# Expert rows and numbers read into SyncE's registers once per pair, rows requested two pairs ahead, another static order

## The chip, the cores and the metric

One Trainium2 chip, one of its cores. The metric is the device time of one execution in microseconds (us), the median of three executions. The engines are named as in the profile: PE is TensorE's matmul, PEld its weight load, DVE is VectorE, ACT is ScalarE, POOL is GpSimd, SP is SyncE, whose queue issues nearly all DMAs.

## What is computed

64 sequences of 128 rows by 128 features pass four layers; a context of 77 rows for each sequence gives the keys and values of four cross-attentions. Cut to what matters:

```python
x = L0(x, ctx)   # x += rope self-attention (causal); x += cross-attention; x += gelu MLP (512 wide)
x = L1(x, ctx)   # x += self-attention; x += cross-attention; x += mixture of 8 experts, 2 per row:
                 #   h = LN(x); vals, idx = top_k(h @ router, 2); gates = softmax(vals)
                 #   x += sum_k gates[k] * (gelu(h @ fc1[idx[k]] + b1) @ fc2[idx[k]] + b2)
x = L2(x, ctx)   # x += Mamba-2 block (conv, decay, scan, gate); x += cross-attention (8 heads)
x = L3(x, ctx)   # LN(x + cross-attention(x, ctx, mask))
```

## The kernel before, in words

The 64 sequences are cut into 16 parcels of four (NB = 4). Four streams (S = 4) run beside each other, each with one parcel at a time. A parcel's work is split at the mixture of experts. The first half is L0 and the attentions of L1 up to the routing; it ends with a scatter of the parcel's normalised rows into a table in HBM (`sent`), sorted by expert into blocks of 128 rows. The second half begins with a gather of the experts' results (`made`) and runs through L2 and L3. Four parcels, one of each stream, make a group; there are four groups. A stream runs first(0), first(1), second(0), first(2), second(1) and so on (`halves_of`).

The experts' work of a group is a fifth stream (`expert_steps`, line 175). It takes the group's 40 blocks in 20 pairs. Each pair has these steps:

- `fetch`: SP reads the two blocks' row numbers from the table `row_of` into registers (line 1950, one `value_load` for each), waits until PE has turned the pair before (`block_turned`), and asks for 2 x 64 KB of rows into `block_rows` (line 1957). `block_rows` holds one pair.
- `take` (one for each block j): SP reads the block's expert number (line 1964), waits until PE has used the old weights, and asks for the 256 KB up-weights and their bias (lines 1967, 1968).
- `take_down`: SP reads both expert numbers again (line 1974), waits for `down_made` of the pair before, and asks for two down-weights (line 1978) and, after `down_ready`, for their biases (line 1982).
- `block_turn` (PE, line 2148): two transposes of `block_rows`; ACT copies the result to `block_cols`.
- `block_up` (PE, line 2155, once for each j) and gelu on ACT (line 2355).
- `block_down` (PE, line 2164, 16 records in the trace) and the bias on DVE (line 2568).
- `give`: SP reads the row numbers again (line 1985), waits for `down_ready`, and writes both blocks to `made` (line 1989).

A `value_load` is three instructions of SP: a TENSOR_LOAD, a FUSED_REGOPS that computes whether the value lies in its bounds, and a SEQ_ASSERT. Every DMA whose address hangs on a register has one more FUSED_REGOPS and a register MOVE ahead of it. Reading costs eight `value_load`s a pair: two in `fetch`, one in each `take`, two in `take_down`, two in `give`.

Each engine runs its instructions strictly in a static order. A planner (`timetable`, line 492) sets it when the program is built: it plays all five streams through with a cost for each step on each engine (`parts`, line 229), a landing time for each transfer (`LAND`, line 306) and a rule for PE's clock (`WINDOW`, `DROP`, `RISE`, line 300), and takes at each point the step that is ready first, shifted by the stream's progress (`LEAD`, `PHASES`), by a number for each kind of step (`EAGER`, line 640) and by changes to these numbers every 60 us of the plan (`CHANGES`, line 659). In SP's queue the experts' requests stand in one row with the parcels' loads, stores and contexts. Around a pair the kernel before has this order of steps:

```python
for p in range(PAIRS):
    out += [("fetch", g, p + 1)]
    for j in range(2):
        out += [("block_up", g, p, j)] + [("take", g, p + 1, j)]
    out += [("block_turn", g, p + 1)]
    out.append(("block_down", g, p))
    out += [("take_down", g, p + 1)]
    out.append(("give", g, p))
```

## Time and profile before

| what | value |
|---|---|
| median of 3 executions | 3789.1 us (3786.15 to 3790.83) |
| profiled execution, its own time | 3775.96 us |
| span of the profile | 3774.2 us |
| granted TensorE clock, mean | 0.94 of full |
| busy | PE 3214.5 us (85%), DVE 2608.9 (69%), ACT 2159.0 (57%), POOL 1246.0 (33%) |
| the chain that ended last | PE 49%, DVE 19%, SP's queue 9%, ACT 8%, issue 8%, POOL 4%, DMA 3% |
| DMA | 212.93 MB, mean 56 GB/s |

The profiled execution is 1.8 us longer than its span and 13.1 us shorter than the median. Busy times count instructions that compute; SP has none, so it stands only in the chain and in the views of its own queue. The slices of the page show DMA low except in four stretches; these are the four groups' expert stages, from the first request for rows (line 1957) to the last result written (line 1989): 725 to 1031 us, 1404 to 1817, 2251 to 2626 and 3136 to 3391.

### The profile page before, as it was taken

What the parts mean: (1) busy time and instruction counts of PE and PEld (TensorE: products, weight loads), DVE (VectorE), ACT (ScalarE), POOL (GpSimd) and SP (SyncE); (2) the same over time, 40 slices, a digit from 0 to 9 for tenths busy, and PEclk for the clock granted to TensorE, in tenths of its full rate; (3) what the DMA queues carried; (4) which work ended last, traced back from release to release, by engine and by line L of the source; (5) the groups of instructions that cost most, each with busy time, mean ns of one, the idle gap of its engine ahead of it and who ended that gap; (6) DMA issues with size and microseconds to landing.
All of it is one profiled execution on the core that took longest, in us unless ns stands there. A gap on an engine that the chain in (4) does not pass through costs nothing.

```text
span 3774.2 us, 86854 instructions
## 1 busy us (share of the span) xinstructions
PE 3214.5 (85%) x30064; PEld 2303.6 (61%) x30064; DVE 2608.9 (69%) x5408; ACT 2159.0 (57%) x4381; POOL 1246.0 (33%) x1615
## 2 busy tenths in 40 slices
PE   7888889877888978998988887999888887778887
PEld 3566556556655646766665566666565665665565
DVE  7886987743578776575878876566888875426775
ACT  3556455556656546777565555667555655554555
POOL 3122324301153253212245444221335424315442
PEclk9999999988989988999999989999999998887899
DMA  6012200144200014312000023322000003440000
GB/s 272 1 73 102 116 3 14 37 119 109 81 24 5 11 55 113 99 33 66 15 22 22 1 55 107 87 61 60 19 19 25 4 25 107 117 122 24 17 2 13
DMA packets 211914, 212.93 MB, mean 56 GB/s; under 512 B 51808, under 2 KB 155168, under 8 KB 211232
## 3 DMA queue, kind: packets, MB, share of 16 engines
q1 hardware_dynamic: 203296, 190.58, 17.0%
q0 software_dynamic: 8192, 16.79, 1.5%
q8 instruction: 252, 4.13, 0.4%
q14 instruction: 174, 1.43, 0.1%
HBM read 135.98 MB, written 71.30 MB: 55 GB/s over the span
## 4 chain that ended last, share of the span: by engine, by line
PE 49%; DVE 19%; SPq 9%; ACT 8%; issue 8%; POOL 4%; DMA 3%; DVEq 0%; ACTq 0%; POOLq 0%
PE ps L2082 12%; PE ps L2094 6%; PE ps L2072 6%; DVE mx L2464 4%; PE ps L2164 4%; PE ps L2102 3%; DVE pr L2470 3%; ACT pt L2308 2%; PE ps L2067 2%; PE ps L2041 2%; DMA block_rows<-sent 2%; PE ps L2114 2%; PE ps L2119 1%; DVE kx L2470 1%; ACT xh L2264 1%
## 5 line engine op out<-in xcount | busy, mean ns | idle before, releaser
L2308 ACT ACTIVATE pt<-ps 77x512 f32<-77x512 f32 (+1 forms) x1408 | 767.7, 590 | 271.2 <-PE ps L2082 268.7
L2464 DVE TENSOR_REDUCE mx<-ps 128x8 f32<-128x616 f32 (+1 forms) x704 | 671.4, 954 | 283.4 <-PE ps L2072 265.1
L2317 ACT ACTIVATE og<-ps 128x256 f32<-128x256 f32 x704 | 268.3, 383 | 578.0 <-PE ps L2094 574.7
L2721 POOL TENSOR_TENSOR kx<-kT,in_tiles 128x308 f32<-128x308 f32 (+1 forms) x384 | 314.5, 819 | 768.0 <-PE ps L2072 690.5
L2082 PE MATMUL ps<-k_sb,pr 128*77 128x128 f32 (+1 forms) x3776 | 536.0, 285 | 24.7 <-DVE pr L2470 12.3
L2082 PEld LDWEIGHTS ps<-k_sb,pr 128*77 128x77 f32 (+1 forms) x3776 | 424.8, 148 | 129.1 <-issue 70.2
L2094 PE MATMUL ps<-pt,v 77*16 77x128 f32 (+2 forms) x11264 | 451.2, 281 | 28.0 <-ACT pt L2308 14.4
L2470 DVE TENSOR_TENSOR pr<-ps,mx 128x616 f32<-128x616 f32 (+1 forms) x472 | 450.2, 954 | 16.2
L2072 PE MATMUL ps<-kx,qT 32*128 32x308 f32 (+2 forms) x2816 | 362.2, 549 | 50.7 <-ACT pt L2308 20.8
L2094 PEld LDWEIGHTS ps<-pt,v 77*16 77x16 f32 (+2 forms) x11264 | 253.7, 98 | 195.4 <-issue 112.8
L2689 POOL TENSOR_SCALAR dt_p<-mv 128x4 f32<-128x4 f32 (+1 forms) x144 | 35.1, 243 | 975.6 <-DVE mv L2423 973.2
L2082 PE MATMUL ps<-k_sb,kx 128*77 128x128 f32 (+1 forms) x1856 | 270.1, 288 | 15.1 <-DVE kx L2470 9.6
L2102 PE MATMUL ps<-k_sb,og 128*128 128x128 f32 x1408 | 234.0, 286 | 34.8 <-ACT og L2317 29.8
L2102 PEld LDWEIGHTS ps<-k_sb,og 128*128 128x128 f32 x1408 | 156.6, 143 | 160.3 <-issue 61.8
L2082 PEld LDWEIGHTS ps<-k_sb,kx 128*77 128x77 f32 (+1 forms) x1856 | 211.9, 150 | 67.2 <-issue 33.9
L2264 ACT ACTIVATE xh<-x,dt_p,rstd 128x128 f32<-128x128 f32 x448 | 184.2, 484 | 95.4 <-POOL dt_p L2692 94.3
L2470 DVE TENSOR_TENSOR kx<-ps,mx 128x616 f32<-128x616 f32 (+1 forms) x232 | 221.1, 953 | 8.0
L2479 DVE RECIPROCAL rc<-ps 128x16 f32<-128x16 f32 (+1 forms) x384 | 95.6, 249 | 188.8 <-PE ps L2102 178.1
L2072 PEld LDWEIGHTS ps<-kx,qT 32*128 32x128 f32 (+1 forms) x2816 | 125.2, 189 | 156.6 <-issue 116.3
L2355 ACT ACTIVATE block_hid<-ps,b_up 128x128 f32<-128x128 f32 x640 | 179.0, 376 | 60.4 <-PE ps L2155 59.1
L2164 PE MATMUL ps<-w_down,block_hid 128*128 128x128 f32 x1280 | 194.1, 316 | 2.1 <-ACT pt L2308 1.0
L2164 PEld LDWEIGHTS ps<-w_down,block_hid 128*128 128x128 f32 x1280 | 187.0, 232 | 8.2 <-issue 3.4
(207 smaller groups left out, 5396.7 us busy)
## 6 DMA issues: line engine op xcount, KB each, us to landing
w_up<-weights SPq DMA_DIRECT2D x160, 256.0 KB, 2.5
w_down<-weights SPq DMA_DIRECT2D x160, 256.0 KB
sent<-block_hid SPq DMA_DIRECT2D x42, 512.0 KB, 6.7
made<-block_hid SPq DMA_DIRECT2D x42, 512.0 KB, 6.6
block_rows<-sent SPq DMA_DIRECT2D x160, 64.0 KB
b_down<-expert_b SPq DMA_DIRECT2D x160, 64.0 KB
made<-block_out SPq DMA_DIRECT2D x160, 64.0 KB, 2.2
cT<-ctx_cols SPq DMA_DIRECT2D x32, 154.0 KB, 3.5
```

The costliest lines, as they stand in the source:

```text
L2072: i = mm(o, qT[s][r, b * L:(b + 1) * L], spread_keys[s][r, pl.slot(("spread", a, s, b), 2), 0:4 * keys], start=mask is None, stop=True)
L2082: i = tr(p[0:keys, j * L:(j + 1) * L], shifted[s][pl.slot(unit, 3)][:, c:c + keys], ident)
L2094: i = mm(ps[32 * j:32 * j + t.slot, pl.banks[step][0], q * L:(q + 1) * L], heads_of(s, t)[0:keys, n, :], pt[s][0:keys, q, j * L:(j + 1) * ...
L2102: i = tr(p[:, q * L:(q + 1) * L], og[:, s % S, q * L:(q + 1) * L], ident)
L2164: i = mm(p[:, j * D:(j + 1) * D], block_hid[:, j, c * L:(c + 1) * L], w_down[:, j, c * D:(c + 1) * D], start=c == 0, stop=c == FC - 1)
L2264: i = go_act(xh[s][0:m, b, :], src[0:m, b, :], ACT.Identity, scale=rstd[s][0:m, b:b + 1], bias=shift[s][0:m, b:b + 1])
L2308: go_act(pt[s][0:keys, q % 2, :], p[0:keys, :], ACT.Exp, scale=t.scale).then_inc(probsT_ready.sem, 1)
L2317: go_act(og[:, s % S, 2 * h * L:2 * (h + 1) * L], p[:, 0:2 * L], ACT.Copy)\
L2355: i = go_act(block_hid[:, j, c * L:(c + 1) * L], p[:, c * L:(c + 1) * L], ACT.Gelu, bias=b_up[:, q % 2, j, c:c + 1])
L2464: link(v_.tensor_reduce(m, tile, AX.X, ALU.max, negate=True))
L2470: tell(dve, v_.tensor_tensor(dst, tile, m.rearrange("p (c h) -> p c h", c=2).unsqueeze(3).broadcast_to([128, 2, 4, keys]), ALU.add), score ...
L2721: tell(pool, g_.tensor_tensor(spread_keys[s][:, pl.slot(step, 2), 0:4 * keys].rearrange("p (h k) -> p h k", h=4), kT[s][:, b * keys:(b + 1 ...
```

## The change

`fetch` reads both row numbers with one load of two neighbours and keeps the registers in `rows_at`; `give` takes them from there. The first `take` of a pair reads both expert numbers in the same way and keeps them in `experts_at`; the second `take` and `take_down` take them from there. The request for a pair's rows is moved one pair forward: after `block_turn` of pair p+1 comes `fetch` of pair p+2, ahead of `take_down` of pair p+1 and `give` of pair p. Buffers and waits of each step are the same. The planner's costs for SP's steps, two landing times and one clock bound are other numbers, and all its order numbers are new.

```diff
@@ def expert_steps(g)
     out = [("table", g), ("fetch", g, 0), ("take", g, 0, 0), ("take", g, 0, 1), ("take_down", g, 0), ("block_turn", g, 0)]
+    out += [("fetch", g, 1)]
     for p in range(PAIRS):
         more = p + 1 < PAIRS
-        out += [("fetch", g, p + 1)] if more else []
         for j in range(2):
             out += [("block_up", g, p, j)] + ([("take", g, p + 1, j)] if more else [])
         out += [("block_turn", g, p + 1)] if more else []
+        out += [("fetch", g, p + 2)] if p + 2 < PAIRS else []
         out.append(("block_down", g, p))
@@ def parts(step)
-        return [(Y, {"keep": 0.3, "give": 0.6, "take_down": 0.8}[kind])]
-    if kind in ("fetch", "take"):
-        return [(Y, 0.5)]
+        return [(Y, {"keep": 0.3, "give": 1.1, "take_down": 2.2}[kind])]
+    if kind == "fetch":
+        return [(Y, 1.9)]
+    if kind == "take":
+        return [(Y, 1.9 - 0.8 * step[3])]
@@
-WINDOW, DROP, RISE = 3.413, 0.4, 0.85
+WINDOW, DROP, RISE = 3.413, 0.47, 0.85
-LAND = {... "fetch": 2.6, "take": 4.0, "take_down": 4.0, ...}
+LAND = {... "fetch": 2.3, "take": 3.2, "take_down": 3.2, ...}
@@ order numbers (LEAD, PHASES, STAY, EAGER, AHEAD, CHANGES: all replaced)
-LEAD = 2.708
-PHASES = (0.1389, 0.25, 0.5, 0.5906, 0.3674)
+LEAD = 4.9515
+PHASES = (0.1943, 0.25, 0.3744, 0.4275, 0.2653)
@@ sync: fetch
-                    at = [nc.sync.value_load(row_of[0:1, g, n:n + 1], min_val=0, max_val=2 * REGION - L) for n in (2 * p, 2 * p + 1)]
+                    _, at = nc.values_load_multi_w_load_instructions(row_of[0:1, g, 2 * p:2 * p + 2], [mybir.EngineType.SP], min_val=0, max_val=2 * REGION - L)
+                    rows_at[g, p] = at
@@ sync: take
-                    n = 2 * p + j
-                    e = nc.sync.value_load(expert_of[0:1, g, n:n + 1], min_val=0, max_val=NE - 1)
+                    if j == 0:
+                        _, of = nc.values_load_multi_w_load_instructions(expert_of[0:1, g, 2 * p:2 * p + 2], [mybir.EngineType.SP], min_val=0, max_val=NE - 1)
+                        experts_at[g, p] = of
+                    e = experts_at[g, p][j]
@@ sync: take_down
-                    of = [nc.sync.value_load(expert_of[0:1, g, n:n + 1], min_val=0, max_val=NE - 1) for n in (2 * p, 2 * p + 1)]
+                    of = experts_at[g, p]
@@ sync: give
-                    at = [nc.sync.value_load(row_of[0:1, g, n:n + 1], min_val=0, max_val=2 * REGION - L) for n in (2 * p, 2 * p + 1)]
+                    at = rows_at[g, p]
```

In the whole program SP's TENSOR_LOADs go from 640 to 160 and its register instructions (ISA below) from 2240 to 1440; its 1179 DMAs stay. ACT's table loads go from 236 to 246. What the order does at three places:

**SP, the request for rows.** Before, in the first group: the results of a pair are written (L1989), then two loads of row numbers with their register work (ISA), then the next pair's rows (L1957).

```order
L1989 ISA
L1989 DMA made<-block_out 128x128
L1950 TENSOR_LOAD row_of
L1950 ISA x2
L1950 TENSOR_LOAD row_of
L1950 ISA x2
L1957 ISA
L1957 DMA block_rows<-sent 128x128
L1957 ISA
```

In the changed program (its lines are some 345 lower: L1606 is the load of row numbers, L1614 the rows, L1637 and L1641 the down-weights and their biases):

```order
L1606 TENSOR_LOAD row_of
L1606 ISA x4
L1614 ISA
L1614 DMA block_rows<-sent 128x128
L1614 ISA
L1614 DMA block_rows<-sent 128x128
L1637 ISA
L1637 DMA w_down<-weights 128x512
L1637 ISA
L1637 DMA w_down<-weights 128x512
L1641 ISA
L1641 DMA b_down<-expert_b 128x128
```

The rows are now asked for ahead of the down-weights, with one load ahead of them in place of two.

**SP, from a pair's biases to what follows.** Before, the biases of the down step (L1982), two loads, the write of the results:

```order
L1982 ISA
L1982 DMA b_down<-expert_b 128x128
L1985 TENSOR_LOAD row_of
L1985 ISA x2
L1985 TENSOR_LOAD row_of
L1985 ISA x2
L1989 ISA
L1989 DMA made<-block_out 128x128
```

Changed: the write of the results (L1648) follows at once and has no register work of its own; then comes the load of the next expert numbers (L1621) and the next up-weights (L1626).

```order
L1641 ISA
L1641 DMA b_down<-expert_b 128x128
L1648 DMA made<-block_out 128x128 x2
L1621 TENSOR_LOAD expert_of
L1621 ISA x4
L1626 ISA
L1626 DMA w_up<-weights 128x512
```

**PE, the start of the second group's expert stage.** Before, the last rows ahead of the first transpose of expert rows (L2148): turned rows and projections of a first half (L2023 to L2050, L2114), masks and scores (L2067, L2072). The last count of the routing (L2140, L2142) ends 14 rows ahead of that transpose.

```order
L2041 MATMUL ps<-hT,w_sb 128x512
L2043 MATMUL ps<-hT,w_sb 128x512
L2041 MATMUL ps<-hT,w_sb 128x512
L2043 MATMUL ps<-hT,w_sb 128x512
L2050 MATMUL ps<-w_sb,hT 128x128 x4
L2114 MATMUL ps<-w_sb,hT 128x128 x4
L2041 MATMUL ps<-cT,w_sb 128x308
L2043 MATMUL ps<-cT,w_sb 128x308
L2050 MATMUL ps<-w_sb,cT 77x128 x4
L2067 MATMUL ps<-k 128x512 x4
L2072 MATMUL ps<-kx,qT 128x512 x4
L2148 MATMUL ps<-k_sb,block_rows 128x128 x2
```

Changed: the last count (L1799, L1801) ends ten rows ahead of the first transpose (L1807); between them stand a Mamba block's decays (L1863), pairs (L1856), conv (L1841), z (L1837) and rows (L1848). The third and fourth groups begin with the same rows.

```order
L1801 MATMUL ps<-chosen,ones 128x8
L1863 MATMUL ps<-qT,k_sb 128x512
L1863 MATMUL ps<-xh,k_sb 128x512
L1863 MATMUL ps<-qT,k_sb 128x512
L1856 MATMUL ps<-kx 128x128 x4
L1863 MATMUL ps<-xh,k_sb 128x512
L1841 MATMUL ps<-hT,w_sb 128x512
L1837 MATMUL ps<-w_sb,hT 128x256 x4
L1841 MATMUL ps<-hT,w_sb 128x512
L1848 MATMUL ps<-k_sb,kx 128x128 x8
L1807 MATMUL ps<-k_sb,block_rows 128x128 x2
L1814 MATMUL ps<-block_cols,w_up 128x128 x8
```

Over the whole of PE's order, the stages from first transpose of expert rows to last down step hold 229, 396, 450 and 156 rows before, and 399, 707, 711 and 200 in the changed program; the first transpose of the first group is row 769 of 3745 before, and row 594 of 3711 in the changed one. The starts of the first group's four Mamba blocks (L2171) stand at rows 1046, 1089, 1400 and 1424 before, a stretch of 378; in the changed program (L1830) at 1155, 1174, 1197 and 1222, a stretch of 67. From the last group's last down step to the first Mamba start of that group are 36 rows before and 114 in the changed program.

## Rows read from the trace of the kernel before

**Rows 1.** The page: busy time by engine; the chain that ended last.

```profile
PE 3214.5 (85%) x30064; PEld 2303.6 (61%) x30064; DVE 2608.9 (69%) x5408; ACT 2159.0 (57%) x4381; POOL 1246.0 (33%) x1615
...
PE 49%; DVE 19%; SPq 9%; ACT 8%; issue 8%; POOL 4%; DMA 3%; DVEq 0%; ACTq 0%; POOLq 0%
```

**Rows 2.** Stretches: length, busy us by engine (PE PEld DVE ACT POOL), PE clock.

```profile
725.00:1031.00 306.00, 246.50 (x2177) 195.54 (x2177) 131.95 (x250) 192.65 (x403) 46.57 (x69) 0.89 0.37 101
...
1817.00:2251.00 434.00, 377.16 (x3845) 261.33 (x3844) 346.84 (x758) 243.77 (x488) 171.94 (x221) 0.97 0.07 19
3136.00:3391.00 255.00, 188.61 (x1352) 161.09 (x1352) 94.91 (x244) 139.08 (x308) 60.10 (x71) 0.87 0.45 120
3391.00:3500.00 109.00, 88.19 (x623) 58.79 (x616) 72.24 (x179) 46.57 (x88) 56.84 (x66) 0.79 0.12 32
```

**Rows 3.** Waits of PE in the four expert stages: us, times, longest.

```profile
PE ps L2148 <- DMA block_rows<-sent: 51.2, 18, 4.2
...
PE ps L2148 <- DMA block_rows<-sent: 23.5, 9, 4.6
...
PE ps L2148 <- DMA block_rows<-sent: 21.3, 9, 7.3
...
PE ps L2148 <- DMA block_rows<-sent: 53.5, 19, 5.2
...
PE ps L2155 <- DMA b_up<-cols: 3.5, 7, 0.7
```

**Rows 4.** Timeline of SP in the first stage, DMAs only: start, us.

```profile
822.25 0.90 SPq L1957 DMA_DIRECT2D block_rows<-sent  x2
...
833.60 0.90 SPq L1957 DMA_DIRECT2D block_rows<-sent  x2
```

**Rows 5.** Chain of waits, first stage, from results written to rows asked.

```profile
820.59 0.35 SPq L1989
820.98 0.27 SPq L1950
...
821.54 0.26 SPq L1950
...
822.25 0.35 SPq L1957
...
822.79 0.35 SPq L1957
```

**Rows 6.** Line 1950: one TENSOR_LOAD, ns min/median/max, and its count.

```profile
L1950 SPq TENSOR_LOAD <-row_of x160: 260/268/623, 715.9 to 3376.1; - x160
```

**Rows 7.** Timeline of PE in the first stage; idle before, in brackets.

```profile
802.16 1.95 PE L2164 MATMUL ps<-w_down,block_hid 128*128 128x128 f32 x16
...
812.53 0.66 PE L2148 MATMUL ps<-k_sb,block_rows 128*128 128x128 f32 x2 [3.83 <-DMA block_rows<-sent]
812.98 3.62 PE L2164 MATMUL ps<-w_down,block_hid 128*128 128x128 f32 x16
```

**Rows 8.** Line 2164 (down step) by stage: length, PE busy, PEld busy, clock.

```profile
725.00:1031.00 306.00, 51.66 (x320) 49.66 (x320) 0.89 0.37 101
1404.00:1817.00 413.00, 43.90 (x320) 42.08 (x320) 0.95 0.28 76
...
3136.00:3391.00 255.00, 54.53 (x320) 53.08 (x320) 0.87 0.45 120
```

**Rows 9.** Timeline of PE where the second stage begins.

```profile
1388.67 0.19 PE L2140 MATMUL ps<-chosen,upto 128*128 128x40 bf16 x1 [0.75 <-DVE chosen L2514]
...
1404.89 1.38 PE L2067 MATMUL ps<-k 128*128 128x512 bf16 x4 [3.75 <-DVE qT L2443]
...
1408.22 0.69 PE L2148 MATMUL ps<-k_sb,block_rows 128*128 128x128 f32 x2
```

**Rows 10.** Groups by line and form: busy us, mean ns, idle before.

```profile
L2182 PE MATMUL ps<-hT,w_sb 128*128 128x512 f32 x128 | 74.3, 685 | 1.2 <-DVE dt_e L2587 1.2
...
L2204 PE MATMUL ps<-qT,k_sb 128*128 128x512 f32 x64 | 35.6, 640 | 10.4 <-POOL qT L2731 7.2 <-DVE kx L2613 2.2 <-ACT block_cols L2346 0.7
...
L2308 ACT ACT_TABLE_LOAD x86 | 110.3, 1283 | 14.0 <-PE ps L2082 12.7
```

More of the change, by code:

```diff
@@ L747 @@
-    {"block_turn": {A: -0.1077, P: -2.9981}, "clear": {Y: -41.4832}, "context": {Y: -25.9617},
-     "conv": {P: -1.1018}, "count": {V: -0.122}, "decay": {A: 5.2895, P: -1.0672}, "gather": {G: -13.0288},
-     "give": {Y: -3.1042}, "keep": {Y: -6.0254}, "out": {P: 0.2514, V: 0.0235}, "project": {A: 1.3267},
-     "route": {A: -0.6705, V: 18.7674}, "rows": {P: 7.41}, "spread": {G: -1.3381},
-     "step_size": {A: 0.0534, V: 40.5797}, "step_size2": {V: -6.9787}, "take_down": {Y: 3.2662},
-     "turn": {P: 0.8989}, "turn_gate": {A: 17.367, P: 0.6818}, "values": {P: 63.6157, V: 33.1402},
-     "weigh": {G: -22.7739}},
@@ new lines @@
+    {"bias_mlp": {G: 67.5617}, "block_turn": {A: 11.6813}, "combine": {V: -3.5085},
+     "conv": {A: 5.0727, P: 19.8313, V: 47.5497}, "count": {V: 13.2922}, "fetch": {Y: -3.7439},
+     "gate_stats": {G: 5.4216}, "hidden": {A: 20.4334, P: 20.0042}, "keep": {Y: -6.3704}, "load": {Y: 39.9603},
+     "mlp": {V: -1.2927}, "pairs": {P: 15.4378, V: -10.8387}, "reload": {Y: 21.6063}, "route": {A: 20.2794},
+     "rows": {P: 39.4248, V: -18.1022}, "scan": {G: 7.5015}, "step_size": {P: 5.9354}, "step_size2": {V: 35.6837},
+     "store": {G: -36.3347}, "take_down": {Y: -0.8461}, "turn_out": {A: 19.4283},
+     "values": {P: 75.2725, V: 85.0459}, "weigh": {G: -15.128}, "z": {P: 12.9037}},
@@ new lines @@
+    {"bias_mlp": {G: 67.5617}, "block_turn": {A: 11.6813}, "combine": {V: -3.5085},
+     "conv": {A: 5.0727, P: 19.8313, V: 47.5497}, "count": {V: 13.2922}, "fetch": {Y: -3.7439},
+     "gate_stats": {G: 5.4216}, "hidden": {A: 20.4334, P: 20.0042}, "keep": {Y: -6.3704}, "load": {Y: 39.9603},
+     "mlp": {V: -1.2927}, "pairs": {P: 15.4378, V: -10.8387}, "reload": {Y: 21.6063}, "route": {A: 20.2794},
+     "rows": {P: 39.4248, V: -18.1022}, "scan": {G: 7.5015}, "step_size": {P: 5.9354}, "step_size2": {V: 35.6837},
+     "store": {G: -36.3347}, "take_down": {Y: -0.8461}, "turn_out": {A: 19.4283},
+     "values": {P: 75.2725, V: 85.0459}, "weigh": {G: -15.128}, "z": {P: 12.9037}},
@@ new lines @@
+    {"bias_mlp": {G: 67.5617}, "block_turn": {A: 11.6813}, "combine": {V: -3.5085},
+     "conv": {A: 5.0727, P: 19.8313, V: 47.5497}, "count": {V: 13.2922}, "fetch": {Y: -3.7439},
+     "gate_stats": {G: 5.4216}, "hidden": {A: 20.4334, P: 20.0042}, "keep": {Y: -6.3704}, "load": {Y: 39.9603},
+     "mlp": {V: -1.2927}, "pairs": {P: 15.4378, V: -10.8387}, "reload": {Y: 21.6063}, "route": {A: 20.2794},
+     "rows": {P: 39.4248, V: -18.1022}, "scan": {G: 7.5015}, "step_size": {P: 5.9354}, "step_size2": {V: 35.6837},
+     "store": {G: -36.3347}, "take_down": {Y: -0.8461}, "turn_out": {A: 19.4283},
+     "values": {P: 75.2725, V: 85.0459}, "weigh": {G: -15.128}, "z": {P: 12.9037}},
```

1407 lines of the change are left out of this document (523 added, 884 removed).

## The prediction

> **What bounds the kernel now.** I read the page first, then the stretches, then who waits for whom, and last SP's own queue. The page shows PE busy for 85% of the span and no other engine above 69% [rows 1]; so PE paces the kernel, and its idle time is what can be won. The same group shows that 9% of the chain that ended last is SP's queue, an engine that computes nothing. The stretches say where. In one without experts' work, 1817 to 2251 us, PE is idle for 434 - 377 = 57 us, 13%, at a granted clock of 0.97. In the first expert stage it is idle for 60 of 306 us, in the last for 66 of 255, and the clock is 0.89 and 0.87 [rows 2]. Look then for what ended PE's waits there: in all four stages the longest item is line 2148, the transposes of a pair's rows, waiting for the transfer of `block_rows`: 51.2 + 23.5 + 21.3 + 53.5 = 149.5 us in 18 + 9 + 9 + 19 = 55 waits [rows 3]. That is 2.7 us in the mean, at 55 of the 80 pairs.
>
> Why the rows are late stands in SP's queue. From one request for rows to the next are 833.60 - 822.25 = 11.35 us [rows 4]. In the chain SP writes results, loads two row numbers, and asks for the rows, one instruction behind the other, with no wait for an engine [rows 5]. A `value_load` with its check takes 821.54 - 820.98 = 0.56 us, of which the TENSOR_LOAD itself is 0.27 [rows 5, 6]; a request takes 822.79 - 822.25 = 0.54 us [rows 5]. A pair has eight loads (4.5 us) and twelve requests (6.5 us): 11 us, which is all of the 11.35. So in the dense stages SP's queue is the pace, and the rows, asked for last, come last.
>
> **What the change does to it.** *Loads.* Eight loads a pair become two, each of two values. A load of two is not in the trace. At least it costs one load, 0.56 us; at most two, 1.12. I take 0.56 + (0.56 - 0.27) = 0.85: one TENSOR_LOAD, two checks, as the order shows (ISA x4 behind one TENSOR_LOAD). A pair then costs SP 11.35 - 8 x 0.56 + 2 x 0.85 = 8.6 us (8.0 to 9.1); the write of results also loses its register work in the order, which I leave out. Over 20 pairs that is 172 us, against 246 and 189 us of PE work in the two dense stages [rows 2]: SP stops being the pace.
>
> *Rows two pairs ahead.* The request now stands ahead of the down-weights and of the results, and its only wait is for the transposes of the pair before, which PE has done before it starts the down step. Before, it stood behind both. It passes six requests (3.2 us) and the wait for DVE's result, more than the mean wait of 2.7 us. What is queued behind it is delayed by 1.9 us (a load of 0.85, two requests of 0.54): the down-weights. In the order they are not needed before the next two up steps and transposes are done, and PE is not seen waiting for them in any listed group, only for up-biases, 3.5 us in the last stage [rows 3]. So the waits for rows go: 149.5 us; below that lies what stays if only the dense stages improve to the usual idle share (next but one).
>
> *Clock.* After a wait PE runs slower: the same 16 matmuls of a down step take 1.95 us with no wait ahead and 3.62 behind a wait of 3.83 us [rows 7]. That is the step from 2.4 to 1.2 GHz. Line 2164 costs 51.66 and 54.53 us in the dense stages and 43.90 in the second, where the clock is 0.95 [rows 8]: 18.4 us more for that line alone. The upper end is all of PE's work there at the clock of 1817 to 2251: 246.5 x (1 - 0.89/0.97) + 188.6 x (1 - 0.87/0.97) = 40 us [rows 2]. I take 30, since the up steps that follow are slowed as well.
>
> *Given back.* Work that is freed meets the next wait. PE is idle for 13% where no expert stalls it, so I keep 0.87 of 149.5 + 30: 156 us.
>
> *Table loads.* Ten more on ACT, 1283 ns each [rows 10]: 13 us if PE waits for all, nothing if ACT's idle time (43%) hides them. I take 6.
>
> *Starts of the stages.* In the changed order ten rows stand between the last count of the routing and the first transpose of expert rows, in three of the four groups. What must happen meanwhile (slots, scatters, table, request, landing) can be bounded by the same place before: the count starts at 1388.67, the transpose at 1408.22, with 3.75 us of idle in between [rows 9], so at most 19.6 us. The rows in between are four decays at 35.6/32 = 1.11 us and two conv matmuls at 74.3/64 = 1.16, two records each [rows 10], 6.8 us, and by estimate some 4 us of short ones (16 matmuls of about a quarter of that width). PE then stands for up to 8.6 us, three times, less the 3.75 of before: 0 to 22 us. I take 18, since the place is the same.
>
> *The end.* 3391 to 3500 us has PE busy for 81% at a clock of 0.79 [rows 2]: the last results are written and four Mamba blocks start together. The changed order has 114 rows of older work between, in place of 36. At the rate of 1817 to 2251 (0.87 x 0.97 = 0.84, against 0.81 x 0.79 = 0.64) 26 us could go; I take 10, since the blocks still start together later.
>
> *Planner numbers.* They cost nothing to run; what they do is the order above.
>
> **Sum.** -156 + 6 + 18 - 10 = -142 us. The profiled execution (3775.96) gives 3634; the median shown is 13.1 us longer, and the comparison is made with such runs: 3789 - 142 = **3647**.
>
> **A rule against it.** A pair has twelve issuing slices on SP of about 0.35 us, 4.2 us of the 11.35 [rows 4, 5]. The Trainium skill's page Perfetto Trace Analysis, section What "DMA-bound" means, counts an issuing sequencer as the bound where its track is solid DMA slices, and names larger descriptors as what matters. By that rule SP at 37% would not be the bound here, and the time would stay: 3789. The rows show the rest of SP's time taken by loads and register work with no wait; the chain runs through them, so I give this little weight.
>
> **Rivals.** *A. The pair's two loads cost as much as four.* SP then needs 9.1 us a pair. PE's own pace in the dense pairs is 11.35 - 2.7 = 8.65, so 0.45 us is missing at the 18 + 19 dense waits, 17 us, and the slow clock (30) stays; the wait is then for up-weights or their biases, which already show [rows 3]. 3647 + 0.87 x 47 = 3688. For it: the checks are not shared. Against: one TENSOR_LOAD is nearly half the cost, and the new order has thinner expert stages.
>
> *B. SP's loads were hidden.* If only the 4.2 us of issuing slices count in a pair, SP has slack, the rows are late for another reason, and what is saved goes into SP's waits: 3789, no change. For it: PE is idle for only 15% in all [rows 1]. Against: PE's waits end with these rows, and the chain to them has no other wait [rows 3, 5].
>
> *C. Slower: the streams march together.* The changed order has the four Mamba starts of its first group within 67 rows of PE's order; before it was 378. If the stretches behind the last three stage starts run like 3391 to 3500, where this happens now (rate 0.64 in place of 0.84), each us of them loses 0.24 us. The gain of 142 and the 8 us that count are eaten when that lasts for 150/0.24 = 625 us in all; at 250 us for each of the three it costs 180: 3827. Against it: expert blocks, which need PE and ACT and hardly DVE, stand ten rows behind the count in those places, and in 1817 to 2251 DVE is busy for 80% without holding PE below 87% [rows 2].
>
> **Chances.** My forecast 0.76, A 0.12, B 0.04, C 0.08. Low end: all of 149.5 + 40 kept, the end's 26, no stalls at the starts, 3573, and some for expert rows that are spread over 399, 707, 711 and 200 rows of the order in place of 229, 396, 450 and 156: 3560. High end: if only the two dense stages fall to 13% idle (246.5/0.87 and 188.6/0.87 give 283 and 217, 61 us), with 13 and 22 against it, 3763; together with A at 3688 I stop at 3740, which leaves out B, C and the tails, about 2 in 10. About 0.2% (8 us) is what a measurement of this kernel can tell from no change. Faster by more: 0.76 + 0.12 = 0.88; within: 0.04; slower: 0.08.
>
> **What would show it.** Right: PE's wait for `block_rows` under 30 us in all, mostly at the first pair of a group; SP's spacing of requests about 8.6 us or PE's own pace where that is longer; a load of two values at 0.85 us; clock 0.94 or more in the first and last expert stage, and the down steps at 44 us or less in a stage; an idle PE of some 8 us ahead of three stage starts. Wrong: up-weights or biases as PE's longest wait in the stages (A); the waits for rows gone but the same 13% idle grown elsewhere, on DVE or POOL in the Mamba parts (C); SP's queue still the chain with the rows late (B).

## The result, and the profile after

The changed kernel takes **3500.14 us** (median of eight executions, 3493.91 to 3517.12); the kernel before took 3787.78 beside it. The ratio is 0.9245, interval 0.9227 to 0.9262: 288 us faster, twice the 142 of the forecast and outside its range. The profiled execution has a span of 3496.7 us; busy time and the chain that ended last, from its page (against [rows 1]):

```profile
PE 3115.2 (89%) x30064; PEld 2235.2 (64%) x30064; DVE 2612.7 (75%) x5408; ACT 2166.2 (62%) x4391; POOL 1246.8 (36%) x1615
...
PE 56%; DVE 24%; ACT 7%; issue 5%; POOL 3%; DMA 2%; SPq 2%; DVEq 0%; ACTq 0%; POOLq 0%
```

PE does the same 30064 matmuls in 99 us less, and its idle time falls from 3774.2 - 3214.5 = 559.7 to 381.5 us, by 178. SP's queue falls from 9% of the chain to 2%. Who waits for whom on PE (against [rows 3]): engine and line, what was waited for, us, times, longest.

```profile
PE ps L1848 <- ACT kx L2027: 26.3, 7, 8.3
...
PE ps L1814 <- DMA b_up<-cols: 10.5, 14, 2.1
...
PE ps L1807 <- DMA block_rows<-sent: 6.1, 6, 3.0
```

The waits for `block_rows`, 149.5 us before, are 6.1; those for up-biases (`b_up`) grew from 5.0 to 10.5. SP's own queue: a load of two values and the request behind it, from the chain of waits in the first stage (start, us), then the loads of line 1621 by themselves, then the requests for rows in the last stage:

```profile
613.61 0.48 SPq L1621
...
614.12 0.15 SPq L1621
...
614.39 0.15 SPq L1621
...
614.65 0.06 SPq L1626
```

```profile
L1621 SPq TENSOR_LOAD <-expert_of x80: 467/484/711, 585.1 to 3067.0; - x80
```

```profile
2956.15 0.89 SPq L1614 DMA_DIRECT2D block_rows<-sent  x2
...
2965.52 0.86 SPq L1614 DMA_DIRECT2D block_rows<-sent  x2
...
2973.86 1.06 SPq L1614 DMA_DIRECT2D block_rows<-sent  x2
...
2983.32 0.86 SPq L1614 DMA_DIRECT2D block_rows<-sent  x2
```

One load of two with its checks takes 614.65 - 613.61 = 1.04 us, nearly twice one value (0.56): its TENSOR_LOAD alone is 0.48 in place of 0.27 [rows 6]. Requests for rows stand 9.37, 8.34 and 9.46 us apart, 9.06 in the mean. In the pair of 8.34 the view of waits shows no wait of SP, as in the pair of 11.35 before [rows 4]; so SP's own work is about 8.34 us a pair. The longer ones hold waits or slower requests: over the last stage SP waits for PE's down step (us, times, longest):

```profile
SPq L1637 <- PE ps L1823: 15.5, 8, 6.7
```

Stretches of the changed kernel, cut at each group's first request for rows and last result written (length, busy us of PE, PEld, DVE, ACT, POOL, PE clock, DMA share, GB/s) (against [rows 2]); the first, third, fifth and seventh rows are the experts' stages:

```profile
584.00:981.00 397.00, 374.07 (x3727) 275.77 (x3726) 268.86 (x462) 289.53 (x597) 86.18 (x126) 1.00 0.28 76
981.00:1167.00 186.00, 150.56 (x1468) 104.59 (x1468) 155.94 (x391) 104.78 (x213) 90.97 (x117) 0.89 0.14 40
1167.00:1800.00 633.00, 595.02 (x5760) 432.69 (x5761) 464.90 (x916) 421.97 (x852) 206.72 (x267) 0.99 0.20 53
1800.00:2022.00 222.00, 182.47 (x1758) 125.49 (x1757) 186.31 (x434) 125.85 (x253) 104.15 (x135) 0.90 0.12 34
2022.00:2657.00 635.00, 599.69 (x5842) 439.15 (x5843) 472.33 (x929) 422.61 (x855) 208.54 (x270) 0.99 0.19 53
2657.00:2867.00 210.00, 170.96 (x1676) 117.24 (x1675) 178.46 (x421) 121.20 (x246) 101.21 (x131) 0.91 0.12 36
2867.00:3082.00 215.00, 201.13 (x1638) 165.18 (x1638) 129.57 (x306) 160.04 (x336) 84.14 (x91) 0.95 0.50 139
3082.00:3497.00 415.00, 351.82 (x3338) 247.08 (x3330) 295.23 (x685) 217.35 (x428) 178.06 (x214) 0.94 0.06 17
```

The picture is turned over. Before, the dense experts' stages were the worst places (PE idle 60 of 306 us, clock 0.89). Now PE is busy for 94% of each stage at a clock of 0.95 to 1.00, and the worst places are the three stretches between the stages: 81 to 82%, clock 0.89 to 0.91, with DVE at 84 to 85%. Of PE's 381 us of idle time 110 lie in the stages, 114 in these three stretches, 63 behind the last result and the rest ahead of the first request. The stages last 397 + 633 + 635 + 215 = 1880 us, 54% of the span. The down steps of the four stages, line 1823 in the same view (against [rows 8]):

```profile
584.00:981.00 397.00, 39.45 (x320) 37.28 (x320) 1.00 0.28 76
1167.00:1800.00 633.00, 41.50 (x320) 38.97 (x320) 0.99 0.20 53
2022.00:2657.00 635.00, 40.60 (x320) 38.43 (x320) 0.99 0.19 53
2867.00:3082.00 215.00, 40.68 (x320) 38.88 (x320) 0.95 0.50 139
```

And PE where the second stage begins (against [rows 9]):

```profile
1158.20 1.02 PE L1841 MATMUL ps<-hT,w_sb 128*128 128x512 f32 x2
1167.44 1.94 PE L1848 MATMUL ps<-k_sb,kx 128*128 128x128 f32 x8 [8.22 <-ACT kx L2027]
1169.47 0.66 PE L1807 MATMUL ps<-k_sb,block_rows 128*128 128x128 f32 x2
```

PE stands 8.22 us here, but ahead of the Mamba rows (L1848), which wait for ACT's `kx`; the transpose of expert rows behind them does not wait here, and only 0.20 and 0.53 us at the third and fourth stage.

### The profile page after: what moved, and what is told of

Its sections match the earlier page's. It is cut to its first block, busy times and chain, and to the rows that moved or that the text cites. A ratio compares the mean times of both kernels' runs of the same rounds, so it can differ in the third digit from the quotient of the medians.

```text
span 3496.7 us, 85604 instructions
## 1 busy us (share of the span) xinstructions
PE 3115.2 (89%) x30064; PEld 2235.2 (64%) x30064; DVE 2612.7 (75%) x5408; ACT 2166.2 (62%) x4391; POOL 1246.8 (36%) x1615
## 4 chain that ended last, share of the span: by engine, by line
PE 56%; DVE 24%; ACT 7%; issue 5%; POOL 3%; DMA 2%; SPq 2%; DVEq 0%; ACTq 0%; POOLq 0%
PE ps L1741 14%; PE ps L1753 7%; PE ps L1731 7%; DVE mx L2123 5%; PE ps L1761 4%; PE ps L1700 3%; DVE pr L2129 3%; PE ps L1823 3%; PE ps L1726 2%; DVE kx L2272 2%; ACT pt L1967 2%; PE ps L1773 2%; PE ps L1709 2%; PE ps L1814 2%; DVE kx L2129 2%
## 5 line engine op out<-in xcount | busy, mean ns | idle before, releaser
L1741 PE MATMUL ps<-k_sb,pr 128*77 128x128 f32 (+1 forms) x3776 | 525.5, 282 | 41.3 <-DVE pr L2129 31.6
L1741 PEld LDWEIGHTS ps<-k_sb,pr 128*77 128x77 f32 (+1 forms) x3776 | 416.6, 147 | 146.1 <-issue 81.3
L1731 PE MATMUL ps<-kx,qT 32*128 32x308 f32 (+2 forms) x2816 | 357.0, 541 | 23.5 <-ACT pt L1967 12.8
L1741 PE MATMUL ps<-k_sb,kx 128*77 128x128 f32 (+1 forms) x1856 | 259.6, 283 | 26.2 <-DVE kx L2129 19.9
L1741 PEld LDWEIGHTS ps<-k_sb,kx 128*77 128x77 f32 (+1 forms) x1856 | 206.1, 148 | 78.9 <-issue 40.2
L1731 PEld LDWEIGHTS ps<-kx,qT 32*128 32x128 f32 (+1 forms) x2816 | 123.0, 186 | 120.7 <-issue 97.4
L2370 POOL TENSOR_TENSOR x<-x,r_sb 128x512 f32<-128x512 f32 x96 | 123.4, 1285 | 185.1 <-ACT xh L1923 121.3
L1814 PE MATMUL ps<-block_cols,w_up 128*128 128x128 f32 x1280 | 173.2, 285 | 16.5 <-DMA b_up<-cols 10.5
L1814 PEld LDWEIGHTS ps<-block_cols,w_up 128*128 128x128 f32 x1280 | 159.6, 199 | 33.3 <-issue 19.0
```

The source lines that it names most:

```text
L1731: i = mm(o, qT[s][r, b * L:(b + 1) * L], spread_keys[s][r, pl.slot(("spread", a, s, b), 2), 0:4 * keys], start=mask is None, stop=True)
L1741: i = tr(p[0:keys, j * L:(j + 1) * L], shifted[s][pl.slot(unit, 3)][:, c:c + keys], ident)
L1814: i = mm(p[:, c * L:(c + 1) * L], w_up[:, j, c * 128:(c + 1) * 128], block_cols[:, j * L:(j + 1) * L], start=True, stop=True)
```

## The experiments

**What is SP's and what is the order's.** Two theories came first. *Theory S*: SP's two edits give most of the 288 us. *Theory O*: the new order gives most. The change has three parts: **L**, two values by one load and kept; **F**, the rows asked for two pairs ahead; **O**, the new order numbers with the planner's costs. All eight combinations were timed. In the old order, F moves only SP's `fetch` steps, after planning; in the new order it is undone in the same way:

```diff
 # F alone in the old order (class Plan)
+        for g in range(GROUPS):
+            for p in range(2, PAIRS):
+                self.order[Y].remove(("fetch", g, p))
+                self.order[Y].insert(self.order[Y].index(("take_down", g, p - 1)), ("fetch", g, p))
 # F undone in the new order: the same, with
+                self.order[Y].insert(self.order[Y].index(("give", g, p - 2)) + 1, ("fetch", g, p))
 # L undone in the new order (fetch; take, take_down and give alike)
-                    _, at = nc.values_load_multi_w_load_instructions(row_of[0:1, g, 2 * p:2 * p + 2], [mybir.EngineType.SP], min_val=0, max_val=2 * REGION - L)
+                    at = [nc.sync.value_load(row_of[0:1, g, n:n + 1], min_val=0, max_val=2 * REGION - L) for n in (2 * p, 2 * p + 1)]
```

Both of SP's edits in the old order (L, F):

> The kernel before with both SyncE edits (two loads a pair, rows asked for two pairs ahead) and the old order of PE, DVE, ACT and POOL untouched. Theory S (SyncE's relief is the gain): PE's 149.5 us of waits for block_rows go, the slow clock behind them goes too, about 3500 to 3600. Theory O (the order, which spreads the experts' work as filler, is the larger part): the waits go but PE keeps about 13% idle elsewhere and the dense stages keep their lower clock: 3630 to 3680, waits for block_rows under 30 us.

The new order with neither (O):

> The changed kernel's order on all engines with both SyncE edits undone: eight loads a pair, rows asked for behind the results written. Theory S: the pace of SyncE (11.4 us a pair) comes back, waits for block_rows of 100 us and more: 3640 to 3700. Theory O: the experts' pairs stand 20 to 30 us apart in three stages, so SyncE is late only in the last stage and at the dense beginnings: 3530 to 3600, waits for block_rows 30 to 80 us.

The loads alone (L):

> The kernel before with only the loads changed (two a pair, registers kept), rows still asked for behind the results. Both theories: SyncE needs about 8.6 us a pair in place of 11.35, the mean wait of 2.7 us goes where SyncE alone held PE: waits for block_rows 20 to 60 us, time 3650 to 3700. If the loads were hidden: 3780.

The place of the request alone (F):

> The kernel before with only the request for rows moved two pairs ahead, eight loads a pair kept. SyncE stays at 11.35 us a pair, so the late transfer should be another one: waits for block_rows under 30 us, waits for up-weights or biases (line of block_up) 50 us and more in their place, time 3700 to 3770. If only the place of the request counts: 3640 to 3680.

The new order with F (F, O):

> The changed kernel with only the loads undone: eight loads a pair again, rows still asked for two pairs ahead, order as changed. If the loads are worth in this order what they are in the old one (3694 to 3619, 75 us): about 3575, and PE waits for up-weights or biases, 50 us and more. If the wider experts' stages hide SyncE's longer pace except at their dense beginnings and in the last stage: 3520 to 3550.

The new order with L (L, O):

> The changed kernel with only the place of the request undone: two loads a pair, rows asked for behind the results of two pairs before. If the place is worth what it is in the old order (3689 to 3619, 70 us): about 3570, with waits for block_rows of 60 to 90 us. If a wide stage hides a late request: 3515 to 3545 and waits under 40 us.

| parts | us | ratio to before, interval |
|---|---|---|
| none (before) | 3787.8 | 1 |
| L | 3688.8 | 0.9729, 0.9704 to 0.9754 |
| F | 3693.6 | 0.9734, 0.9711 to 0.9758 |
| L, F | 3618.7 | 0.9544, 0.9504 to 0.9583 |
| O | 3664.5 | 0.9658, 0.9638 to 0.9679 |
| L, O | 3623.4 | 0.9575, 0.9543 to 0.9606 |
| F, O | 3547.1 | 0.9382, 0.9350 to 0.9414 |
| L, F, O (the change) | 3500.1 | 0.9245, 0.9227 to 0.9262 |

PE's longest wait for a transfer in four of them, from the view of waits: L, then F (two rows), O, and L with O.

```profile
PE ps L2152 <- DMA block_rows<-sent: 81.1, 43, 5.1
```

```profile
PE ps L2159 <- DMA b_up<-cols: 55.9, 46, 3.5
...
PE ps L2168 <- DMA w_down<-weights: 17.2, 11, 2.9
```

```profile
PE ps L1807 <- DMA block_rows<-sent: 132.3, 35, 10.9
```

```profile
PE ps L1811 <- DMA block_rows<-sent: 97.1, 31, 9.7
```

The medians come from several series, in which the kernel before took 3780 to 3794 us, and the intervals are 0.2 to 0.4% to either side; so a difference of two rows is uncertain by some 14 to 18 us. Read the table in both directions. In the old order L takes off 99 us, F 94, both 169: they mend the same waits, so some 24 are shared. With F alone the rows are on time and the next transfers in SP's queue are late, up-biases and down-weights; with L alone the rows are still late, by less. L's time lies in its range, with more waits left than expected (81 us for 20 to 60); F's lies between its two ranges. The order takes off 123 alone and 119 on top of L and F. So Theory S has 169 of the 288 us, Theory O 119, and neither is the whole; with both edits in the old order the time lies between the two ranges. That the two sums agree does not mean that the parts are independent: on top of L alone the order is worth 65 us, on top of F alone 147. In the new order F is worth more, 117 us alone and 123 with L, and L less, 41 alone and 47 with F. By itself the new order does not shorten the waits for rows much (132 us, in fewer and longer ones, where Theory O had 30 to 80; its time falls into Theory S's range), and still wins. A wide stage does not hide a late request: the new order with L alone missed both its ranges, 3623.4 us with 97 us of waits. One rival stays untested: the new order was planned with SP's new costs and the old one was never planned again with them, so the 119 hold what that is worth as well.

**Is it how wide the experts' stages are?** With both edits in the old order the stages last 241 + 386 + 435 + 197 = 1259 us, 35% of the span; in the changed kernel 54%. Two re-plans were meant to move only that: one number, the experts' entry in the planner's phases, for the first three groups:

```diff
 # the changed kernel: closer
-        key = (t + lead * (work[n][m] + PHASES[n]) - eager...
+        key = (t + lead * (work[n][m] + (0.0 if n == S and step[0] != 'clear' and step[1] < GROUPS - 1 else PHASES[n])) - eager...
 # the old order with L and F: wider, 0.6 in place of 0.0
```

> The changed kernel planned again with one number changed: the experts' phase of the first three groups 0.0 in place of 0.2653, so that their stages hold 253, 437 and 432 rows of PE's order (399, 707 and 711 in the changed kernel, 229, 396 and 450 before); the last stage comes out longer (340 in place of 200), table loads 210 in place of 246. Theory W (the width of the stages, experts' matmuls as filler among the streams, is what the order brought): the time goes back by more than half of the order's 119 us, 3565 to 3630, and PE's idle share rises in the stretches between stages. Theory P (the streams' own order and phases brought it): 3490 to 3530.

> The kernel before with both SyncE edits, planned again with one number changed: the experts' phase of the first three groups 0.6 in place of 0.3674, stages of 303, 632 and 567 rows of PE's order in place of 229, 396 and 450; table loads 265 in place of 236, which can cost up to 37 us. Theory W: 3540 to 3590, PE's idle share below 12%. Theory P: 3610 to 3660.

Measured: 3767.5 us (ratio 0.9955, 0.9938 to 0.9972) and 3955.1 (1.0450, 1.0402 to 1.0498). Every range was missed, and the second run lost where wider stages should have won. The planner rebuilds the whole order when one number moves, so these runs changed far more than the width; they show that the numbers fit one order, and do not tell what width alone is worth.

**Are the experts' matmuls the filler that the new order spreads out?** *Theory W* says yes; *Theory P* says that the streams themselves march better. Here no step moves: of four matmuls of each up and down step, three are left out.

```diff
-                    for c in range(FC):          # up; likewise in down
+                    for c in range(1):
```

> The changed kernel with three quarters of the experts' matmuls left out: of the four matmuls that each up step and each down step does for a block and a row half, only the first is kept. All loads, requests, gelus, biases and the order of the rest stay. In the changed kernel up and down steps cost PE 173.2 + 162.2 = 335 us, so about 250 us of PE work go. Theory W (the new order wins because the experts' matmuls run in the gaps that the four streams leave on PE, over 54% of the run in place of 35%): these matmuls take time that PE would otherwise stand, so little is won by leaving them out, and the slower clock takes some back: 3420 to 3490 us, PE's share inside the experts' stages falling from 94% to below 88%. Theory P (the streams themselves march better in the new order and PE is the pace in the stages): the time falls by nearly all that PE loses, 3250 to 3300 us, the share in the stages staying above 91%.

> The same cut (three quarters of the experts' matmuls left out) in the old order with both of SP's edits, which took 3618.7 us. Here the first and last stage are almost experts' work alone (241 and 197 us), and SP needs about 8.6 us a pair, 172 us for twenty, so they can lose 69 and 25 us at most by SP's pace. Theory W: in these two stages the experts' matmuls are no filler, so they give back 60 to 90 us together, and the two wide stages little: 3500 to 3560 us, that is a larger fall than the changed kernel's. Theory P: all four stages lose what PE loses, as far as SP lets them: 60 to 90 from the dense ones and about 60 each from the wide ones: 3410 to 3440 us.

Measured: **3509.4** (0.9275, 0.9236 to 0.9314) and **3624.1** (0.9580, 0.9538 to 0.9622): nothing is won in either order. The new order fits W's side, a little above its range; the old one fits neither, as its dense stages should have shrunk. The up and down steps of the changed kernel, then of its thin version (groups by line: busy us, mean ns, then idle before), show what was taken out:

```profile
L1814 PE MATMUL ps<-block_cols,w_up 128*128 128x128 f32 x1280 | 173.2, 285 | 16.5 <-DMA b_up<-cols 10.5 <-DVE kx L2272 3.9 <-DVE pr L2285 1.5
L1823 PE MATMUL ps<-w_down,block_hid 128*128 128x128 f32 x1280 | 162.2, 281 | 7.1 <-ACT block_hid L2014 2.7 <-DVE kx L2272 1.6 <-issue 1.4
```

```profile
L1814 PE MATMUL ps<-block_cols,w_up 128*128 128x128 f32 x320 | 72.2, 323 | 47.2 <-DMA b_up<-cols 16.4 <-DVE kx L2272 9.1 <-ACT pt L1967 8.5
...
L1823 PE MATMUL ps<-w_down,block_hid 128*128 128x128 f32 x320 | 53.9, 294 | 7.2 <-ACT block_hid L2014 3.4 <-DVE kx L2272 1.6 <-issue 1.1
```

335.4 - 126.1 = 209 us of the experts' matmul time are gone and the run's time stays. PE's busy time falls by only 121 (3115.2 to 2994.2): the other matmuls took 88 us more. In the thin version's second and last stage PE is busy for 89% and 81% and the clock falls to 0.96 and 0.84, while the stages keep their length:

```profile
1167.00:1802.00 635.00, 562.74 (x5266) 389.05 (x5266) 464.89 (x916) 419.13 (x847) 205.93 (x267) 0.96 0.19 53
...
2872.00:3088.00 216.00, 174.76 (x1160) 128.57 (x1161) 131.36 (x306) 159.48 (x337) 83.98 (x91) 0.84 0.50 138
```

So a PE that the profile shows at 94% is not by that the pace of these stages. The lower clock is part of this result: what the 88 us of slower matmuls cost is not told apart, so the run shows that nothing is won in sum, not that the experts' matmuls are free. The Trainium skill's page Perfetto Trace Analysis, section Identifying the Most-Contended Engine, says that the busy share of matmuls is a poor measure of how close TensorE is to roofline. This run fits that: 94% busy, and 209 us could be taken out without the time following. But since the old order covers them as well (3618.7 to 3624.1), this is no reason why the new one wins.

**Are the experts' other steps the reason?** The next pair leaves out all steps of 19 of each group's 20 pairs, on every engine, and keeps the order of the rest. (Its *Theory S* is not the one above; both of its theories are defined in its expectation.)

```diff
+        experts = ("fetch", "take", "take_down", "block_turn", "block_up", "block_down", "give")
+        self.order = {engine: [step for step in steps if step[0] not in experts or step[2] == 0]
+                      for engine, steps in self.order.items()}
-            return g * PAIRS + p + 1
+            return g + p + 1
 # pair_before (left out here): the pair before is the one of the group before
-                    pool.wait_ge(blocks_given[s // S], 16 * BLOCKS)
+                    pool.wait_ge(blocks_given[s // S], 16 * 2)
```

> The changed kernel with the order of everything else kept, and the experts' steps of 19 of the 20 pairs of each group left out on every engine (requests, transposes, copies, up and down matmuls, gelus, biases, results): the four streams almost alone. The thin run had 209 us of the experts' matmul time taken out and stayed at 3509, so PE's busy share is not what paces these stages. Theory S (the order's 118 us lie in how the four streams' own steps stand to each other): both orders fall by about the same and the difference to the old order stays above 90 us. Theory T (they lie in how the experts' other steps, gelus on ACT, requests on SP and the chain of a pair, stand among the streams' steps; the old order packs twenty pairs into 241 and 197 us): without these steps the difference falls below 50 us. The level by T: DVE's work of the stages at the rate of the stretches between them (270 + 462 + 470 + 129 = 1331 us at 0.82 in place of 1879 us), 3245 us; if the experts' steps other than matmuls are covered too, 3400 to 3500.

> The old order with both of SP's edits (3618.7 us), the same steps of 19 of 20 pairs left out. Theory S: above the new order's time of this call by more than 90 us. Theory T: within 50 us of it. By DVE's work of the stages at a rate of 0.82 (130 + 266 + 300 + 95 = 791 us in place of 1259), 3325 us; if the experts' other steps are covered, 3500 to 3610.

Measured: **3450.3** (0.9133, 0.9105 to 0.9161) and **3536.9** (0.9337, 0.9305 to 0.9370). Nearly all the experts' work is worth 50 us in the new order and 82 in the old. The difference between the orders is 87 us by medians (77 by the ratios), where it was 118 (113): about 70% of it is there with one pair of experts left in each group. By the intervals each of the two differences is uncertain by some 16 us, so the share is a rough one. 87 is just short of the 90 of that pair's Theory S, and above the 50 of T. The two orders did not fall by about the same, as Theory S also had it. Busy time of the new and then the old order without the experts:

```profile
PE 2902.4 (84%) x27480; PEld 1988.4 (58%) x27480; DVE 2583.3 (75%) x5332; ACT 1779.9 (52%) x3561; POOL 1244.7 (36%) x1615
```

```profile
PE 2958.3 (84%) x27480; PEld 2003.6 (57%) x27480; DVE 2576.8 (73%) x5332; ACT 1790.0 (51%) x3565; POOL 1243.7 (35%) x1615
```

The same 27480 matmuls take 56 us less in the new order, and the spans differ by 91 us (3446.1, 3536.8): 35 us of PE's idle time, 56 of PE's busy time.

**What sets the streams' pace?** Is it DVE's feeding (D), PE's work for the streams (E), or chains over several engines (F, here a theory's name)? The maximum ahead of a softmax over half of the keys takes 280 us from DVE; the heads' transposes done twice were meant to give PE 231 us more.

```diff
-                    link(v_.tensor_reduce(m, tile, AX.X, ALU.max, negate=True))
+                    link(v_.tensor_reduce(m, tile[:, :, :, 0:keys // 2], AX.X, ALU.max, negate=True))
 # the other run
-                    for q in range(t.quads):
+                    for q in [*range(t.quads)] * 2:
```

> The changed kernel with the maximum ahead of each softmax taken over half of the keys (part of the computation left out; order and all other work stay). The 704 reduces take 671 us of DVE; by the two forms (799 ns for 616 elements, 1224 for 1024, that is 1.04 ns each) 280 us go. Theory D (the streams' march is set by how DVE is fed: DVE is 84% busy between the experts' stages and 75% in all): 200 us or more of the 280 come off, below 3300. Theory E (PE's work for the streams sets it, the experts' matmuls alone being covered): under 100 come off, above 3400. Theory F (the streams' chains of PE, DVE and ACT set it, no engine by itself): 100 to 200, 3300 to 3400.

> The changed kernel with the 1408 transposes of the heads (231 us of PE, on the streams' chain between two waits) done twice. Theory D: PE has room, under 80 us are added, below 3580. Theory E: 200 us or more are added, above 3700. Theory F: 80 to 200, 3580 to 3700.

> The old order with both of SP's edits (3618.7 us) and the maximum over half of the keys: 280 us of DVE go. If the new order wins because it keeps DVE fed where the old one leaves it idle (DVE 72% busy in place of 75%), less comes off here than in the new order: Theory D 140 to 200, 3420 to 3480. Theory E: under 100, above 3520. Theory F: as much as in the new order, within 30 us.

> The old order with both of SP's edits and the transposes of the heads done twice (234 us of PE more). Theory D: under 80 us are added, below 3700. Theory E: 200 or more, above 3820. Theory F: 80 to 200, 3700 to 3820. If the new order packs PE more tightly, it pays more for them than the old one does.

| run | us | ratio, interval | against the same order |
|---|---|---|---|
| new order, half reduce | 3458.7 | 0.9149, 0.9122 to 0.9175 | -41 of 280 |
| new order, transposes twice | 3609.5 | 0.9537, 0.9508 to 0.9567 | +109 of 158 |
| old order, half reduce | 3564.2 | 0.9420, 0.9394 to 0.9446 | -54 of 280 |
| old order, transposes twice | 3708.0 | 0.9792, 0.9758 to 0.9827 | +89 of 157 |

The last column sets the change of time beside the busy time that was moved. DVE's falls by 277 and 279 us. The transposes' own does not double, as matmuls that follow each other overlap (1408 of 284 ns in the mean are 231 us busy); in the changed kernel, then with the transposes twice:

```profile
L1761 PE MATMUL ps<-k_sb,og 128*128 128x128 f32 x1408 | 231.3, 284 | 34.6 <-ACT og L1976 31.7 <-ACT pt L1967 1.5 <-DVE pr L2129 0.6
```

```profile
L1761 PE MATMUL ps<-k_sb,og 128*128 128x128 f32 x2816 | 389.1, 280 | 33.2 <-ACT og L1976 30.3 <-ACT pt L1967 1.5 <-DVE pr L2129 0.6
```

D falls: of what is taken from DVE 15% come back in the new order and 20% in the old, although DVE is 84% busy between the stages. PE's steps on the streams' chains cost 69% and 57% of the busy time that they really added. The times lie in F's ranges on PE and in E's on DVE, where in the old order F's fits as well; but E asked for 200 us or more on PE, above the 158 and 157 that were added, so its range was out of reach and E is not ruled out. What the runs show is that time on these PE steps weighs about three to five times as much as time on DVE, and that the two orders do not differ in this clear of the noise; the new order is not shown to relieve one resource. The first of these runs is also the fastest of all that keep the experts' work whole. A softmax does not hang on which number is taken off before the exponential, as long as none overflows; half a maximum guards less well, so it is a lead and not a finished version.

## Why the prediction was wrong, step by step

**SP's part: right in size within 13 us, one reading too strong.** The forecast had -156 us for loads and request together; in the old order they gave 3787.8 - 3618.7 = 169. The profiles split it as the forecast did: PE's idle time falls by 559.7 - 449.2 = 110 (forecast 130, which is 0.87 of 149.5), and PE's busy time by 3214.5 - 3166.3 = 48 (forecast 26, from the clock). The clock was underestimated, what is given back too: waits for up-biases, the next request in the queue, are 24.0 us in place of 5.0. The down steps of a stage, 51.66 and 54.53 us in the dense ones [rows 8], cost 39 to 42 everywhere in the changed kernel. One reading was too strong: that SP's queue alone is the pace of the dense stages. The 11.35 us of [rows 4] are one of the shortest spacings there. From 759.57 to 912.97 us the requests stand 12.8 us apart in the mean, and in that stretch SP waits in its turn for PE's down step (us, times, longest):

```profile
SPq L1978 <- PE ps L2164: 16.8, 10, 3.4
```

**A load of two: 1.04 us, not 0.85.** It lies near the upper bound of 1.12, as rival A had it. But SP's own pair is 8.34 us, below the 8.6 of the forecast and not the 9.1 of A. Part of that is the write of results, whose register work the forecast left out: from one write to the next are 0.45 us in place of 0.55. What A made of the load did not come: the clock of the last stage is 0.95, not 0.87. A's wait for up-biases is there, with 10.5 us.

**Starts of the stages: the size was right (8.2 to 8.3 us, three times, forecast up to 8.6), the way to it was not.** It is the Mamba rows that wait for ACT's `kx`, not the transposes for expert rows. ACT waits there for DVE, which works off 23 short instructions for the group's slots and table (1152.80 to 1159.19 us) ahead of the last two parts of the conv. Timeline of DVE, then of ACT, ahead of the second stage:

```profile
1152.80 0.19 DVE L2188 TENSOR_TENSOR place<-ps,taken 128x32 f32<-128x32 f32 x1
...
1159.00 0.19 DVE L2219 TENSOR_TENSOR row_of<-start,valid 1x40 int32<-1x40 f32 x1
...
1161.15 2.30 DVE L2272 SCALAR_TENSOR_TENSOR kx<-ps,c_sb,kx 128x508 f32<-128x508 f32 x3
```

```profile
1163.49 0.63 ACT L2027 ACTIVATE kx<-kx 128x512 f32<-128x512 f32 x1 [5.38 <-DVE kx L2272]
...
1166.66 0.63 ACT L2027 ACTIVATE kx<-kx 128x512 f32<-128x512 f32 x1 [1.57 <-DVE kx L2272]
```

So the table that the forecast named is behind the stall, by way of DVE's order and a Mamba block. No run moved it, so its price in time is not shown; nor is that of the ten table loads (+6).

**The end: -10 forecast; the place changed as forecast, its price is not shown.** In the 109 us behind the last result PE is now busy for 88% at a clock of 0.98, before for 81% at 0.79 [rows 2]:

```profile
3082.00:3191.00 109.00, 95.77 (x958) 65.89 (x950) 76.22 (x181) 61.32 (x124) 49.37 (x62) 0.98 0.10 28
```

From the last result to the end are 415 us in place of 383; more work lies behind it, so the stretch alone does not give the price.

**The failed step: the new order, costed at +6 + 18 - 10 = +14 us, measured -119 on top of SP's edits.** The forecast read the order at the places where it touched SP's queue and the stages' ends, and left nearly all of the 3711 rows of PE's order at no change, without a reason given. The wider stages stood only in the low end, with 13 us (3573 to 3560). The counts in the section on the change told of a re-ordering of the whole program, and a term for it of either sign would have had to reach as far as the 119. What the 119 consist of is settled in part: some 70% are there with nearly all the experts' work left out, and leaving out three quarters of the experts' matmuls wins nothing in either order. Between both edits in the old order and the changed kernel, PE's idle time falls by 449.2 - 381.5 = 68 us and its busy time by 51, over many lines. The transposes of normalised rows, in the changed kernel and then in the old order with both edits (groups by line: busy us, mean ns, then idle before), are the largest single gain among PE's waits, with the scores (L1731, 24 us less) close behind:

```profile
L1682 PE MATMUL ps<-k_sb,xh 128*128 128x128 f32 (+1 forms) x576 | 91.2, 284 | 34.2 <-ACT xh L1923 24.3 <-ACT xh L1921 5.5 <-DVE block_out L2227 1.9
```

```profile
L2031 PE MATMUL ps<-k_sb,xh 128*128 128x128 f32 (+1 forms) x576 | 93.7, 289 | 59.8 <-ACT xh L2272 42.9 <-ACT xh L2270 10.7 <-ACT og L2325 3.0
```

That is 26 us of idle time less. It is a balance and not a cause: the transposes of the scores less their maximum (L1741, L2090 in the old order) wait about as much longer. Their wait for DVE's `pr`, in the changed kernel and then in the old order with both edits (us, times, longest):

```profile
PE ps L1741 <- DVE pr L2129: 31.9, 43, 4.1
```

```profile
PE ps L2090 <- DVE pr L2478: 13.8, 19, 1.9
```

Which of the streams' moved steps make the gain stays open: no run moved one kind of step by itself, and the re-plans moved too much to tell.

**Rival B (SP hidden) and the rule beside it.** L alone, which takes away no DMA and makes none larger, gave 99 us: the register loads between the issuing slices held the requests back. The Trainium skill's page Perfetto Trace Analysis, section What "DMA-bound" means, counts a sequencer as the bound where its track is solid DMA slices. By that the time would have stayed; here the measurement decides.

**Rival C (streams march together).** The crowding is there, and it costs where it stands, but it is short. The first group's four Mamba starts lie between 1111 and 1216 us, before between 1085 and 1469. In the 62 us ahead of the second stage PE is busy for 65% at a clock of 0.75, and ahead of the third and fourth it is alike (63 to 66%, clock 0.72 and 0.75). C let a poor stretch of 250 us follow each of three stage starts; behind the second stage's start PE is busy for 93% at 0.97:

```profile
1105.00:1167.00 62.00, 40.26 (x139) 23.92 (x138) 52.20 (x151) 28.29 (x48) 43.41 (x48) 0.75 0.18 52
```

```profile
1167.00:1417.00 250.00, 232.91 (x2046) 176.30 (x2047) 175.31 (x406) 161.80 (x329) 107.20 (x123) 0.97 0.28 75
```

By C's own price (a rate of 0.65 x 0.75 = 0.49 in place of 0.84) three times 62 us would cost some 78 us, an estimate; the rest of the order wins more than that. Between the stages lie only 186 + 222 + 210 = 618 us, and with both edits in the old order 380 + 441 + 426 = 1247 us at 84 to 87%; the rest of that work has moved into the stages, where PE is busy for 94%.

## What to carry to other kernels

Where a change brings a new static order, read the order as a term by itself, over the whole program, with a range of both signs; the places next to the edit tell little of it. A transfer that is late in an in-order queue costs its wait and the slower matmuls after it, and when one is mended the next in the same queue may be late: move the request and shorten the queue together. Before calling a busy engine the pace, take work from it and see whether the time follows.

## What the runs showed of the chip that was not expected

One load of two neighbouring values into SP's registers takes 1.04 us with its checks, against 0.56 for one: the TENSOR_LOAD itself grows from 0.27 to 0.48, so of the eight loads' 4.5 us a pair some 2.1 stay, and most of what is saved is the repeated reading. A stage with PE busy for 94% at a clock of 0.99 keeps its length of 633 to 635 us when 32 us of PE's busy time are taken out of it (595.0 to 562.7), with the clock at 0.96; over the program 209 us left out of the experts' steps lowered PE's busy time by 121 (3115.2 to 2994.2), as the other matmuls took 88 more.
